# Routed experts in slots of 32 rows, four to a group, with weights partly read by register, and routing tables ahead of two shared down projections

### Which function is being tuned?

```python
def _router(x2, gate_w, bias_e):          # 16 experts in 4 groups of 4
    scores = sigmoid(x2 @ gate_w.T)
    sc = scores + bias_e
    # a group's score is the sum of its two best; the best 2 groups stay,
    # of them the best 4 experts are taken
    ...
    topk_w = topk_w / (topk_w.sum(-1, keepdims=True) + 1e-20) * 2.5
    return topk_idx, topk_w

def body(acc, inp):
    wu, wd, cw = inp                      # (256, 512), (512, 256), weight of each token
    y = relu2(x2 @ wu.T) @ wd.T           # relu2(x) = relu(x) ** 2
    return acc + cw[:, None] * y, None
routed, _ = scan(body, zeros, (up_w, down_w, combine.T))
shared = relu2(x2 @ shared_up.T) @ shared_down.T      # inner width 1024
out = x + routed + shared
```

### What does the change do?

Slots have 32 rows and a group has four, so the worst case needs 20 groups instead of 24: groups 0 to 3 are static, 4 to 19 dynamic. In a dynamic group PE reads the weights of the first slot in place, at an address from a register that it loads itself; DVE copies those of the second and third slot, ACT those of the fourth, in rings of four copies. The ranks are computed with each pair of experts compared once. `entries` comes ahead of `down_half(0)` and `down_half(1)`, `counts` within `up(2)`, and on DVE two subtractions of the shared expert go behind the tables. The order of the expert loads changes.

```diff
-    SLOT = P // 2
+    SLOT = P // 4
...
-        up_copy = [at(f"up_copy{i}", [P, NQ, HALF], xT_at + i * NQ * HALF * 4) for i in range(2)]
-        down_copy = [at(f"down_copy{i}", [P, NQ, HALF], (ring_at, hw_at)[i]) for i in range(2)]
+        NC = 4
+        up_copy = [at(f"up_copy{i}", [P, HALF], xT_at + i * HALF * 4) for i in range(NC)]
+        down_copy = [at(f"down_copy{i}", [P, HALF], (ring_at, hw_at)[i // 2] + i % 2 * HALF * 4) for i in range(NC)]
...
+        def copy_no(g, q):
+            return (NQ - 1) * (g - GS) + q - 1
+        def place(g, q):
+            return copy_no(g, q) % NC
+        def last_user(g, q):
+            n = copy_no(g, q) - NC
+            return GS + n // (NQ - 1) if n >= 0 else None
...
-            for e in (0, 1, 2):
+            for e in (0, 1, 2, 9):
                 load_routed(e)
             for e in range(FIRST):
                 sp.wait_ge(u_lo, e + 1)
@@ -497,19 +514,17 @@
             load_routed(3)
             sp.wait_ge(up_mm, IC * NSH)
             load_routed(8)
+            sp.wait_ge(idx_ok, 1)
+            for e in (7, 12, 13):
+                load_routed(e)
             sp.wait_ge(acc_mm, FIRST)
             load_routed(4)
             load_routed(5)
-            sp.wait_ge(ent_mm, 1)
-            load_routed(12)
-            sp.wait_ge(idx_ok, 1)
-            load_routed(7)
             sp.wait_ge(acc_mm, FIRST + 1)
-            load_routed(6)
-            for e in (9, 13, 14, 15):
+            for e in (6, 14, 15):
                 load_routed(e)
-            sp.wait_ge(up_copied, NG - GS)
+            sp.wait_ge(hs_up, NG)
...
+            def third_of(g):
+                d = NQ * (g - GS) + NQ - 1
+                return nc.values_load(slot_expert[0:1, d:d + 1], engines=[mybir.EngineType.Activation], min_val=0, max_val=NE - 1)
+            def copy_up(g, expert):
+                q = NQ - 1
+                if g == GS:
+                    act_e.wait_ge(up_mm, IC * NSH)
+                    for i in range(GS):
+                        act_e.wait_ge(wx_in[i], 16 * NQ)
+                if (v := last_user(g, q)) is not None:
+                    act_e.wait_ge(hs_up, v + 1)
+                copy(up_copy[place(g, q)][:], WX[:, bass.ds(expert * (2 * HALF), HALF)]).then_inc(up_third, 1)
+            def copy_down(g, expert):
+                q = NQ - 1
+                if g == GS:
+                    act_e.wait_ge(acc_mm, NSH - 1)
+                if (v := last_user(g, q)) is not None:
+                    act_e.wait_ge(ys_mm, v + 1)
+                copy(down_copy[place(g, q)][:], WX[:, bass.ds(expert * (2 * HALF) + HALF, HALF)]).then_inc(down_third, 1)
             act_e.wait_ge(idx_ok, 1)
+            third = {}
             for g in range(NG + 2):
+                if GS <= g + 1 < NG:
+                    third[g + 1] = third_of(g + 1)
+                    copy_up(g + 1, third[g + 1])
                 if g < NG:
                     group_hidden(g)
                 if 1 <= g <= NG:
                     group_hidden_T(g - 1)
+                if GS <= g - 1 < NG:
+                    copy_down(g - 1, third.pop(g - 1))
                 if g >= 2:
                     group_results(g - 2)
...
-            def ranks(dst, c1, c2, v, n):
-                mine = v[:].unsqueeze(3).to_broadcast([P, NB, n, n])
-                other = v[:].unsqueeze(2).to_broadcast([P, NB, n, n])
-                V_.tensor_tensor(c1[:], other, mine, ALU.is_gt)
-                link(V_.tensor_tensor(c2[:], other, mine, ALU.is_equal))
-                link(V_.tensor_tensor(c2[:], c2[:], earlier[:, 0:n, 0:n].unsqueeze(1).to_broadcast([P, NB, n, n]), ALU.mult))
-                link(V_.tensor_tensor(c1[:], c1[:], c2[:], ALU.add))
-                link(V_.tensor_reduce(out=dst[:], in_=c1[:], op=ALU.add, axis=AX.X))
-            def routing(between):
+            def ranks(dst, c, v, n):
+                h = n // 2
+                while h:
+                    pairs = c[:].rearrange("p (m x) -> p m x", x=2 * h * (n + 1))
+                    first, second = (pairs[:, :, o:o + h * n].rearrange("p m (i j) -> p m i j", j=n)[:, :, :, 0:h] for o in (h, h * n))
+                    v_first, v_second = (flat(v).rearrange("p (m k h) -> p m k h", k=2, h=h)[:, :, k, :] for k in range(2))
+                    shape = [P, NB * n // (2 * h), h, h]
+                    V_.tensor_tensor(first, v_second.unsqueeze(2).to_broadcast(shape), v_first.unsqueeze(3).to_broadcast(shape), ALU.is_gt)
+                    last = V_.tensor_tensor(second, v_first.unsqueeze(2).to_broadcast(shape), v_second.unsqueeze(3).to_broadcast(shape), ALU.is_ge)
+                    h //= 2
+                link(last)
+                all_pairs = c[:].rearrange("p (b x) -> p b x", b=NB)[:, :, 0:n * n].rearrange("p b (i j) -> p b i j", j=n)
+                link(V_.tensor_reduce(out=dst[:], in_=all_pairs, op=ALU.add, axis=AX.X))
+            def routing():
...
+                dve.wait_ge(up_mm, 2 * FIRST)
...
-            routing(lambda: gated_half(0, 1))
+            routing()
+            gated_half(0, 1)
+            weights()
+            rows_of_groups()
             gated_half(1, 1)
-            weights()
             gated(FIRST)
-            rows_of_groups()
             slot_experts()
...
-            def named(g):
-                d = NQ * (g - GS)
+            def middle_of(g):
+                d = NQ * (g - GS) + 1
                 _, values = nc.values_load_multi_w_load_instructions(
-                    slot_expert[0:1, d:d + NQ], engines=[mybir.EngineType.DVE], min_val=0, max_val=NE - 1)
+                    slot_expert[0:1, d:d + NQ - 2], engines=[mybir.EngineType.DVE], min_val=0, max_val=NE - 1)
                 return values
-            def copy_up(g, expert):
-                if g == GS:
+            def copy_up(g, q, expert):
+                if g == GS and q == 1:
                     dve.wait_ge(up_mm, IC * NSH)
                     for i in range(GS):
                         dve.wait_ge(wx_in[i], 16 * NQ)
-                if g >= GS + 2:
-                    dve.wait_ge(hs_up, g - 1)
-                for q in range(NQ):
-                    last = V_.tensor_copy(up_copy[g % 2][:, q, :], WX[:, bass.ds(expert[q] * (2 * HALF), HALF)])
-                last.then_inc(up_copied, 1)
-            def copy_down(g, expert):
-                if g == GS:
+                if (v := last_user(g, q)) is not None:
+                    dve.wait_ge(hs_up, v + 1)
+                V_.tensor_copy(up_copy[place(g, q)][:], WX[:, bass.ds(expert * (2 * HALF), HALF)]).then_inc(up_copied, 1)
+            def copy_down(g, q, expert):
+                if g == GS and q == 1:
                     dve.wait_ge(acc_mm, NSH - 1)
-                if g >= GS + 2:
-                    dve.wait_ge(ys_mm, g - 1)
-                for q in range(NQ):
-                    last = V_.tensor_copy(down_copy[g % 2][:, q, :], WX[:, bass.ds(expert[q] * (2 * HALF) + HALF, HALF)])
-                last.then_inc(down_copied, 1)
+                if (v := last_user(g, q)) is not None:
+                    dve.wait_ge(ys_mm, v + 1)
+                V_.tensor_copy(down_copy[place(g, q)][:], WX[:, bass.ds(expert * (2 * HALF) + HALF, HALF)]).then_inc(down_copied, 1)
             group_rows(0)
...
-            for g in range(NG + 1):
-                if g - 1 >= GS:
-                    copy_down(g - 1, named(g - 1))
-                if g > NG - NL:
+            middle = {}
+            for g in range(NG + 2):
+                if GS <= g - 2:
+                    copy_down(g - 2, 2, middle.pop(g - 2)[1])
+                if GS <= g - 1 < NG:
+                    copy_down(g - 1, 1, middle[g - 1][0])
+                if GS <= g + 1 < NG:
+                    middle[g + 1] = middle_of(g + 1)
+                    copy_up(g + 1, 1, middle[g + 1][0])
+                    copy_up(g + 1, 2, middle[g + 1][1])
+                if NG - NL < g <= NG:
                     tokens_of(g - 1)
                 if g + 1 < NG:
                     group_rows(g + 1)
-                if GS <= g + 2 < NG:
-                    copy_up(g + 2, named(g + 2))
...
-            up(2)
-            counts()
+            up(2, counts)
             pe.wait_ge(relu_ok, FIRST + 2)
             up(3)
             pe.wait_ge(cnt_ok, 1)
+            entries()
             down_half(0)
             down_half(1)
-            entries()
...
+            first = {}
+            def first_of(g):
+                d = NQ * (g - GS)
+                first[g] = nc.values_load(slot_expert[0:1, d:d + 1], engines=[mybir.EngineType.PE], min_val=0, max_val=NE - 1)
...
+                    pe.wait_ge(up_copied, (NQ - 2) * (g - GS + 1))
+                    pe.wait_ge(up_third, g - GS + 1)
                 if g < 2:
                     pe.wait_ge(relu_ok, IC * NSH)
                 else:
@@ -1607,7 +1670,12 @@
                 for c in range(DC):
                     for q in range(NQ):
                         o = c * IC * P
```

(75 more changed lines are left out.)

### What does the profiler show before the change?

One profiled execution on the slowest core, in us unless ns is written; L12 is line 12 of the kernel. 1 busy time (PEld: TensorE's weight loads), 2 busy tenths in 40 slices (PEclk: granted clock), 3 DMA queues, 4 the chain that ended last, 5 costly groups with the idle time before them and its releaser, 6 DMA issues.

```text
span 397.2 us, 6027 instructions
## 1 busy us (share of the span) xinstructions
PE 354.0 (89%) x2132; PEld 246.2 (62%) x2132; DVE 249.3 (63%) x482; ACT 166.6 (42%) x405; POOL 89.7 (23%) x112
## 2 busy tenths in 40 slices
PE   1998889999999989877778999958999999999994
PEld 1977667677677567665667797844455555555352
DVE  3755957655697377476675589703114777777677
ACT  2447365544664754556647243101233233333300
POOL 5400000000012113023222300073244445432200
PEclk9999899999999999999698999987999999999999
DMA  7892599864342270520003703699933343431492
GB/s 210 298 410 92 181 417 397 300 235 166 91 148 80 82 290 28 197 121 26 2 27 107 253 40 106 227 392 377 390 125 133 108 129 111 132 107 54 146 381 108
DMA packets 16861, 71.74 MB, mean 181 GB/s; under 512 B 3008, under 2 KB 3520, under 8 KB 14272
## 3 DMA queue, kind: packets, MB, share of 16 engines
q1 hardware_dynamic: 12672, 57.72, 39.0%
q0 software_dynamic: 4160, 13.63, 9.8%
HBM read 62.96 MB, written 8.39 MB: 180 GB/s over the span
## 4 chain that ended last, share of the span: by engine, by line
PE 63%; DVE 17%; ACT 6%; DMA 5%; issue 4%; POOL 4%; DVEq 0%; SPq 0%; POOLq 0%; ACTq 0%
PE bank L1637 10%; PE bank L1611 9%; PE bank L1270 8%; PE bank L1494 7%; PE bank L1272 7%; PE bank L1271 7%; DMA xs<-x_rows,from_row 4%; DVE res L1250 3%; PE bank L1593 2%; ACT hw L773 2%; PE bank L1622 2%; PE bank L1393 1%; PE bank L1464 1%; PE bank L1419 1%; DVE bank L883 1%
## 5 line engine op out<-in xcount | busy, mean ns | idle before, releaser
L1494 PE MATMUL bank<-ring,wT 128*128 128x384 f32 x128 | 43.9, 486 | 0.0
L1190 DVE COPY xsT<-bank 128x512 f32<-128x512 f32 x24 | 16.6, 691 | 36.0 <-PE bank L1593 26.2
L596 POOL DMA_INDIRECT xs<-x_rows,from_row x24 | 23.3, 970 | 52.5 <-DVE to_row L1007 29.8
L1048 DVE TENSOR_TENSOR cT<-ring_T,cT 128x512 fp32r<-128x512 f32 x48 | 30.5, 685 | 5.8 <-ACT cT L656 5.8
L1494 PEld LDWEIGHTS bank<-ring,wT 128*128 128x128 f32 x128 | 23.7, 190 | 13.4
L556 POOL TENSOR_TENSOR rstd<-var,mhalf 128x1 f32<-128x1 f32 x12 | 7.4, 614 | 108.1 <-DVE var L858 108.1
L818 ACT ACTIVATE ys<-bank,s_cw 128x512 f32<-128x512 f32 x21 | 14.4, 688 | 41.2 <-PE bank L1637 41.2
L1637 PE MATMUL bank<-down_copy,hsT 128*64 128x512 f32 x128 | 31.0, 605 | 0.5 <-DVE ys_l L1231 0.5
L603 POOL DMA_INDIRECT y_rows<-ys,to_row x21 | 21.8, 1036 | 41.5 <-ACT ys L818 41.5
L805 ACT ACTIVATE hs<-bank 128x256 f32<-128x256 f32 x24 | 9.2, 385 | 50.4 <-PE bank L1611 43.1
L1611 PE MATMUL bank<-up_copy,xsT 128*64 128x256 f32 x256 | 30.3, 379 | 0.0
(11 more groups left out here) (299 smaller groups left out, 831.5 us busy)
## 6 DMA issues: line engine op xcount, KB each, us to landing
WX<-in_experts SPq DMA_DIRECT2D x16, 1024.0 KB, 6.6
ring_T<-in_ctxT SPq DMA_DIRECT2D x16, 768.0 KB, 7.0
ring<-in_ctx SPq DMA_DIRECT2D x16, 768.0 KB, 6.0
yr<-y_rows SPq DMA_DIRECT2D x8, 512.0 KB, 7.4
raw<-in_experts SPq DMA_DIRECT2D x3, 1024.0 KB, 4.9
res<-in_x SPq DMA_DIRECT2D x4, 256.0 KB, 4.8
raw<-in_wqT SPq DMA_DIRECT2D x4, 256.0 KB, 4.8
raw<-in_woT SPq DMA_DIRECT2D x1, 1024.0 KB, 11.1
```

What stands on the lines that cost most here:

```text
L596: nc.gpsimd.indirect_dma_start(out=xs[:, s % NXS, :], out_offset=None, in_=x_rows, in_offset=bass.IndirectOffsetOnAxis(ap=from_row[:, s:s ...
L1048: V_.tensor_tensor(cT[:, g % 2, 1, t, :], ring_T[:, g % RING_T, t, :], f32(cT[:, g % 2, 0, t, :]), ALU.subtract).then_inc(cTlo_ok, 1)
L1494: last = mm(bank[B_O][:, 0:TD], wT[:, g % 2, k * P:(k + 1) * P], ring[:, g % RING, k, :], start=(c == 0 and k == 0), stop=(c == NCH - 1 an ...
```

### How fast was the old version?

| | us |
|---|---|
| median of 3 runs | 402.85 (399.76 to 402.88) |
| the profiled execution | 398.89, span 397.2, granted clock 0.972 |
| PE busy | 354.0 (89%) |
| DVE, ACT, POOL busy | 249.3, 166.6, 89.7 |
| up projections of dynamic groups (L1611, up_copy), busy | 30.3 |
| up projections of static groups (L1611, WX), busy | 17.1 |
| down projections of dynamic groups (L1637, down_copy), busy | 31.0 |
| share of L1611 and L1637 in the chain that ended last | 9% and 10% of the span |

### What happened to the run time?

New time over old: 0.9731, so faster.

The kernel takes 389.53 us (389.41 to 390.19, 4 runs) against 401.44 us before: ratio 0.9731, 95% interval 0.9687 to 0.9775, 11.9 us off. The profiled execution took 390.19 us, its span is 388.1 us.

The account below looks back on a forecast made before the run. The prediction took PE to bound the routed experts. Its sum: 402.85 - 17.6 (fewer groups) + 9 (fetches on PE) - 1.5 (earlier start, less weight waits) = 392.8 us, range 384 to 402.

Parts of the forecast that it names:

- Four slots of 32 rows cost PE what two of 64 rows did: Routed loop on PE: four 32-column tiles run side by side, groups fall from 24 to 20, 4 x 4.40 = 17.6 us off.
- The fetch of the expert number on PE: Between up projection and transposes of 16 dynamic groups: register load and six addresses add 0.55 us a group, 9 us.
- Routing tables that are ready earlier: Ahead of first routed groups: gathers some 4 us forward, 3.43 us PE idle gone, weight loads then end the waits; 1.5 us gain.
- DVE and ACT have room for the copies: Dynamic groups: DVE keeps four 0.69 us copies, ACT adds 2.1 us to its 1.46 us, inside the period.
- The tail: Stretch from the last group's up projection to the kernel's end; the prediction gave it no term.
- The rival: 16 dynamic groups: PE fetch and addresses, or ACT-PE-ACT copy chain, add over 1.2 us each, 19 us or more; 406 us, chance 0.11.

### Why was the prediction right, and which terms were off?

The forecast was 392.8 us, a gain of 10.05 from the 402.85 us that the kernel before had then; measured were 389.53 us, 11.9 less than the kernel before, whose median over four runs is 401.44 us. The main cause was named; two of its other terms were wrong by 9 and 5 us in opposite directions, and a third was left out.

- *Four slots of 32 rows cost PE what two of 64 rows did, so four groups of 24 go: 17.6 us.* Right, and the main cause of the outcome. A group came every 4.39 us with 32 passes in its up projection, as it had with 16 passes (4.40 us), and the groups behind the fourth took 18.2 us less in all. That they do so because the column tiles run side by side was shown by swapping two loops so that the passes on one tile follow each other: the same 32 passes took 4.39 us instead of 1.73 and the kernel 438.98 us. The Trainium skill states the rule in "TensorEngine Tiling (Array Packing)", Key Properties: "Different tiles can execute LdWeights and Matmul in parallel". The trace agrees: the passes of four tiles start within 0.01 us of each other, and each is listed with 0.38 us. The Trainium skill, in Theoretical Speedup of "TensorEngine Tiling (Array Packing)", has up to 4x for a dimension of at most 32. Here a pass took 54 ns with four tiles in turn against 137 ns on one tile alone, 2.5x.
- *The fetch of the expert number on PE costs 0.55 us in each of 16 groups, 9 us.* This step failed: it cost nothing that can be seen. The fetch costs the time of PE's sequencer and not of its array: it takes about 0.5 us there while the array still has the rest of the up projection to do, and the period did not move. With two fetches a group the kernel took 390.52 us, and its groups behind the fourth 0.8 us more in all, where a second term of 9 us would have made 398 us; only with four, 409.25 us, did PE stand 1.3 us in each group. The estimate had been taken from DVE, which stood idle for 0.86 us ahead of its copies in each group of the kernel before. With all copies on DVE its loads of 0.74 us lie in the chain of waits; why such a load shows on DVE and not on PE was not tested apart. In the Trainium skill, "Advanced Engine Details and Errata", Sequencer and Instruction Queues, the sequencer pushes engine instructions into a queue, in which they wait for semaphores and resources. The trace agrees: PE's fetch was over at 328.9 us while the array ran its up projection until 329.8 us.
- *Routing tables that are ready earlier and the end of a 3.43 us wait, with the weight loads ending the waits instead: 1.5 us gain.* The earlier start was there, group 0 came 4.8 us sooner. The wait for the weights was mis-sized: group 1 now needs four experts, experts 12 and 13 stand in the queue ahead of 4, 5 and 6, and PE idled 9.9 us, so that group 3 came 3.9 us later than before. The term is +3.9, not -1.5. With experts 12 and 13 moved behind 6 the wait was 5.8 us and the kernel took 387.22 us, 1.9 us less than the changed kernel if both are counted from the start of the router, which leaves out what executions differ by ahead of it. With the tables put back behind the down projections (the shorter ranking stayed) and experts 4 and 5 ahead in the queue it took 388.96 us, and 2.2 us less than the changed kernel counted from the router's start. So the tables' part of the change brought nothing here and cost about 2 us with the order of loads that came with it; how much each of the two costs was not separated. In that run too group 3 came 1.9 us later than in the kernel before.
- *DVE and ACT have room for the copies.* Right: shared between the two, the copies left the period at 4.39 us, with DVE busy 28.8 of 40 us in the steady loop. With all copies on DVE it was busy 36.9, the period rose to 4.73 us and the kernel took 398.81 us.
- *The tail.* It had no term, and took 2.4 us: with a ring of four copies instead of two whole groups, the last down projections wait for copies and for results behind them. This is read from the two traces; no run took these waits away. With all copies on DVE the same stretch grew from 29.1 to 31.7 us.
- *The rival: the fetches, or a chain from ACT's copy over PE to ACT's copy, stretch the dynamic groups by over 1.2 us each, 406 us.* It did not happen, the period stayed. Its sum was off too: 19.2 us in place of 9 make 403 us.

The sum with the terms as measured: -18.2 + 3.9 + 2.4 = -11.9 us. That the forecast came within 3.3 us of the measured 389.53 us is in part luck: the fetch, charged with 9 us, cost nothing, while the weights took 5.4 us and the tail 2.4 us more than their terms. Without the charge for the fetch the forecast's own sum is 383.8 us, just below its range of 384 to 402. The remaining 2 us are the groups (0.6) and the kernel before, which is 1.4 us faster by four runs than by the three of the forecast.

### What carries over to other kernels?

Price a group of narrow matmuls by the tiles that run side by side, and keep passes of different column tiles next to each other in the program: the order of two loops was worth 49 us here. A register load on PE was free here as long as the array had work queued in front of it, so count how far the sequencer is ahead (by estimate some 0.6 us here after one load) before charging it. Whenever a stage is made to start earlier or to need more data in its first step, write down the order and the gates of the loads in front of it: the start that came 4.8 us earlier was lost in a wait of 9.9 us for weights, of which 4.1 us went when two experts that weren't needed yet were moved back in the queue. And compare stretches of the traces from a common event, not whole times alone, when differences of two us matter: the part ahead of the router, the same in the changed kernel and all its variants, differed by up to 3.3 us between executions.

### What did the runs show of the hardware?

- A float32 pass of 256 columns on a 32-column tile took 137 ns when the next one was on the same tile, 54 ns with four tiles in turn, and 108 ns with two tiles of 64 (1.73 us for 16). So four tiles did not give four times the rate of one, and they gave twice the rate of two. Why one tile alone takes 137 ns, and not four times 54, is not shown.
- After 9.9 us of idle time the first up projection took 3.64 us instead of 1.93; the granted clock was 0.50 while it ran (278.7 to 282.3 us), the lower of its two levels (1.2 of 2.4 GHz), and 1.00 from 290 us on. With the tables put back group 0 came late instead, after 3.2 us of idle time, four transposes and another 0.85 us, and it was group 0 that took 3.64 us, and group 1, 2.1 us of idle time later, ran in 1.93 us.
- A load of one number into a register took 0.30 us on PE and 0.28 us on ACT, of two numbers 0.52 us and of three 0.74 us on DVE, each with 0.15 to 0.19 us of register arithmetic for each number.
